# Spreading the weight quantiser of the last layer over the experts' chunks

## The chip, the cores and the metric

The kernel runs on all 8 cores of one Trainium2 chip. Each core does one sample of the batch and talks to no other core. The time of a run is that of its slowest core, in microseconds. TensorE (PE) multiplies, ScalarE (ACT) applies functions, VectorE (DVE) does elementwise work and reductions, GpSimd (POOL) helps with elementwise work, SyncE (SP) issues transfers. Each engine carries out its own list of instructions in order; semaphores tie the lists together.

## The reference, cut to what matters

```python
# layer 0, second half: a mixture of 8 experts, the best 2 of each row weighted by softmax
up   = einsum('bsd,end->bsen', y, W1)          # y: 512 rows x 128, W1: 8 experts x 352 x 128
gate = einsum('bsd,end->bsen', y, W2)
h    = silu(up) * gate
out  = einsum('bsen,emn->bsem', h, W3)
comb = einsum('bsem,bse->bsm', out, w_full)    # w_full: 8 weights per row, 6 of them zero
...
# layer 1, second half: a gated MLP on 4-bit values
def fp4_quant_dequant(x):                      # blocks of 16 along the last dim
    scale = maximum(max(abs(xb)) / 6, 1e-12)
    xn = xb / scale
    return GRID[searchsorted(MID, abs(xn))] * sign(xn) * scale
def fp4_linear(x, w):
    return einsum('bsk,nk->bsn', fp4_quant_dequant(x), fp4_quant_dequant(w))
out = fp4_linear(silu(fp4_linear(x, w_gate)) * fp4_linear(x, w_up), w_down)
```

The three weights w_gate, w_up (352 x 128) and w_down (128 x 352) do not depend on the input rows, so they can be quantised at any time before layer 1's second half.

## The kernel before, in words

The 512 rows of a core stay in on-chip memory all the way. The program runs through four stages: attention of layer 0 (16 heads), the experts of layer 0 (class `MoePhase`), attention of layer 1 (8 heads), the 4-bit MLP of layer 1 (`Fp4Phase`). The order of work in the stages is written out by hand; no scheduler moves it.

The experts. TensorE's list is: for each expert e from 0 to 7, `expert(e)`, then `finish(e - 1)`, and at the very end `finish(7)`. `expert(e)` has three chunks of 128, 128 and 96 hidden columns. A chunk has number n = 3e + c and is 6 matmuls of 512 columns (line 750: up and gate, each as a sum of three products of split values), written to bank n % 3 of `up` and of `gate`. `finish(e)` is 12 matmuls with W3 (line 767; the profile counts each as 2, so 24) into the bank `down`; only the first half of `finish(7)` goes to another bank, `misc`, and the second half to `down`.

ScalarE takes each chunk's silu (line 808), VectorE multiplies it with gate (`hidden`, line 877), and once per expert adds the weighted result to X (VectorE's `finish`, line 889, four instructions). VectorE's list for expert e is: three `hidden`, then other work, then `finish(e - 1)`.

The waits on which this turns:
- chunk n on TensorE waits for `hidden` of chunk n - 3, whose banks it takes;
- TensorE's `finish(e)` waits for the three `hidden` of e and for `down_read` >= e, that is for VectorE's `finish(e - 1)`, which empties the bank `down`;
- TensorE's `finish(7)` waits for `fp4.read` >= 3 in place of that, as the third weight has to have left the bank `misc`; its second half waits for VectorE's `finish(6)`.

The quantiser. Each of the three weights (`wg`, `wu`, `wd` in this order, one shared set of scratch tiles) passes eight steps, each waiting for the one before: 0 block maximum (line 336), 1 scale (338), 2 reciprocal (340), 3 product with the reciprocal (342), 4 absolute value on ScalarE (316), 5 and 6 rounding (344, 346), 7 product with the scale (349). Seven are VectorE's. Before the change VectorE does all of weight k in one block between the third `hidden` and `finish` of expert k + 2, and ScalarE does step 4 after its silus of that expert. When quantised, a weight is turned by three TensorE transposes (lines 943 and 946) into the bank `misc`, at the end of experts 4, 5 and 6, and ScalarE copies it out (lines 957, 959, 960), after the silus of the same expert. GpSimd scales the third weight after that (lines 1444, 1445).

GpSimd, between experts 0 and 4, subtracts to make the low parts of W1 and W2 of experts 4 to 7 (line 1368), and after the last of these clears and prepares tiles of layer 1 (lines 1360 to 1439).

Of the kernel before, what the change touches and what calls it, by code (L numbers as in the profile page):

```python
# [185 lines left out]
def wait(engine, semaphore, value):  # L186

    if value > 0:
        engine.wait_ge(semaphore, value)
# [19 lines left out]
class Clock:  # L209
# [8 lines left out]
    def keep(self, pe, bank, columns):  # L218
        pe.wait_ge(self.ready, 1)
        for first in range(0, columns, BANK):  # L220
            n = min(BANK, columns - first)
            self.nc.tensor.matmul(bank[:, 0:n], self.zeros[:, 0:P], self.zeros[:, 0:n], start=True, stop=True)  # L222
# [68 lines left out]
class Quantizer:  # L291
# [21 lines left out]
    def scalar(self, act, use, width):  # L313

        act.wait_ge(self.done, self.STEPS * use + self.SIZE)
        self.nc.scalar.activation(self.size[:, 0:width], self.z[:, 0:width], ACT.Abs, scale=LEAD)\
            .then_inc(self.done, 1)

    def vector(self, dve, use, n, out, x):
        v, width = self.nc.vector, x.shape[-1]  # L320
        blocks = width // FP4
        unit, inverse = self.unit[:, 0:blocks], self.inverse[:, 0:blocks]
        z, size = self.z[:, 0:width], self.size[:, 0:width]

        def split(a):
            return a.rearrange("p (n c) -> p n c", c=FP4)

        def each(a):
            return a.unsqueeze(2).broadcast_to([P, blocks, FP4])

        if n == self.SIZE:
            return

        wait(dve, self.done, self.STEPS * use + n)
        if n == 0:
            last = v.tensor_reduce(unit, split(x), AX.X, ALU.max, apply_absolute_value=True)
        if n == 1:
            last = v.tensor_scalar(unit, unit, 1.0 / 12.0, 0.5e-12, ALU.mult, ALU.max)
        if n == 2:
            last = v.reciprocal(inverse, unit)  # L340
        if n == 3:
            last = v.scalar_tensor_tensor(split(z), split(x), BELOW, each(inverse), ALU.mult, ALU.mult)
        if n == 5:
            last = v.scalar_tensor_tensor(z, size, WHOLES, z, ALU.max, ALU.add)
        if n == 6:
            last = v.scalar_tensor_tensor(z, size, WHOLES, z, ALU.max, ALU.subtract)
        if n == 7:

            last = v.scalar_tensor_tensor(split(out), split(z), -1.0, each(unit), ALU.mult, ALU.mult)
        last.then_inc(self.done, 1)  # L350
# [345 lines left out]
class MoePhase:  # L696
# [32 lines left out]
    def tensor(self, pe, fp4):  # L729
        nc, w, sem, ident = self.nc, self.w, self.sem, self.shared["ident"]  # L730

        keep, idle = self.shared["clock"].keep, self.shared["pv"]
        keep(pe, idle, 34 * BANK)
        for t in range(TB):
            pe.wait_ge(sem["yn_ready"], 1 + t // 2)
            last = nc.tensor.transpose(self.misc[:, t * P:(t + 1) * P], self.yn[:, t, :], ident[:, :])
        last.then_inc(sem["turned"], 1)
        def expert(e):
            pe.wait_ge(w["low_ready"], e + 1)
            for c in range(3):  # L740
                n = 3 * e + c

                wait(pe, sem["hid_ready"], n - 2)
                col = e * DE + c * P
                for out, k in ((self.up, 0), (self.gate, 1)):
                    for p, (weight, y) in enumerate(((w["high"], self.y_high), (w["low"], self.y_high),
                                                     (w["high"], self.y_low))):
                        if n == 0 and p == 2:
                            pe.wait_ge(sem["y_low_ready"], 1)
                        last = nc.tensor.matmul(out[0:CH[c], n % 3, :], weight[:, k, col:col + CH[c]], y[:, :],  # L750
                                                start=p == 0, stop=p == 2)
                last.then_inc(sem["ug_ready"], 1)

        def finish(e):
            if e == 0:
                pe.wait_ge(w["w3_scaled"], 6)
            pe.wait_ge(sem["hid_ready"], 3 * (e + 1))
            if e < E - 1:
                wait(pe, sem["down_read"], e)
            else:  # L760
                pe.wait_ge(fp4.read, 3)
            for t in range(TB):
                if e == E - 1 and t == TB // 2:
                    last.then_inc(sem["down_ready"], 1)
                    wait(pe, sem["down_read"], e)
                for c in range(3):
                    last = nc.tensor.matmul(self.down_bank(e, t)[:, t * D:(t + 1) * D],  # L767
                                            self.hid[0:CH[c], e % 2, c, t * P:(t + 1) * P],
                                            w["w3"][0:CH[c], c, e, :], start=c == 0, stop=c == 2)
            last.then_inc(sem["down_ready"], 1)  # L770

        keep(pe, idle, 2 * BANK)
        pe.wait_ge(sem["y_high_ready"], 1)
        for e in range(E):
            expert(e)
            if e == 0:

                pe.wait_ge(sem["yT_ready"], 1)
                pe.wait_ge(w["small_loaded"], 16 * w["SMALL"])
                for t in range(TB):  # L780
                    last = nc.tensor.matmul(self.misc[:, t * E:(t + 1) * E], self.yT[:, t * P:(t + 1) * P],
                                            w["router"][:, :], start=True, stop=True)
                last.then_inc(sem["routed"], 1)
            if e:
                finish(e - 1)
            if 0 <= e - 4 < 3:
                fp4.tensor(pe, e - 4)
        finish(E - 1)

    def scalar(self, act, fp4, later):  # L790

        nc, w, sem = self.nc, self.w, self.sem
        act.wait_ge(sem["turned"], 1)
        act.wait_ge(w["small_loaded"], 16 * w["SMALL"])
        nc.scalar.activation(self.y_high[:, :], self.misc, ACT.Copy, scale=w["rms"][:, 0:1])\  # L795
            .then_inc(sem["y_high_ready"], 1)
        nc.scalar.activation(self.yT[:, :], self.misc, ACT.Copy, scale=w["rms"][:, 0:1]).then_inc(sem["yT_ready"], 1)
        for e in range(E):
            if e == 1:
                act.wait_ge(sem["gap_ready"], 1)  # L800
                nc.scalar.activation(self.half[:, :], self.gap[:, :], ACT.Tanh, scale=0.5)\
                    .then_inc(sem["half_ready"], 1)
            for c in range(3):
                n = 3 * e + c
                act.wait_ge(sem["ug_ready"], n + 1)

                wait(act, sem["hid_ready"], n - 2)
                nc.scalar.activation(self.silu[0:CH[c], n % 3, :], self.up[0:CH[c], n % 3, :], ACT.Silu)\  # L808
                    .then_inc(sem["silu_ready"], 1)
            later(act, e)  # L810
            if 0 <= e - 2 < 3:
                fp4.sizes(act, e - 2)
            if 0 <= e - 4 < 3:
                fp4.scalar(act, e - 4)

    def vector(self, dve, fp4, later):

# [2 lines left out]
        steps = Steps(dve, sem["chain"])  # L820
# [50 lines left out]
        def hidden(e, c):  # L871
            n = 3 * e + c
            dve.wait_ge(sem["silu_ready"], n + 1)
            if c == 0:

                wait(dve, sem["down_ready"], e - 1)
            nc.vector.tensor_tensor(self.hid[0:CH[c], e % 2, c, :], self.silu[0:CH[c], n % 3, :],  # L877
                                    self.gate[0:CH[c], n % 3, :], ALU.mult).then_inc(sem["hid_ready"], 1)

        def finish(e):  # L880

# [12 lines left out]
        for e in range(E):  # L894
            for c in range(3):
                hidden(e, c)
            if e == 0:
                route()
            if 0 <= e - 2 < 3:
                fp4.vector(dve, e - 2)  # L900
            later(dve, e)
            if e:
                finish(e - 1)
# [16 lines left out]
class Fp4Weights:  # L920
# [6 lines left out]
        self.quantize = Quantizer(nc, lambda n, *a: sb("w4_" + n, *a), sem("w4_quantized"), 3 * D)  # L927
        self.turned, self.read = sem("w4_turned"), sem("w4_read")

    def vector(self, dve, n):  # L930
        raw = self.w[self.NAMES[n] + "_raw"]
        if n == 0:
            dve.wait_ge(self.w["raw_loaded"], 16 * 7)
        for step in range(Quantizer.STEPS):
            self.quantize.vector(dve, n, step, raw[:, :], raw[:, :])

    def tensor(self, pe, n):
        raw, ident = self.w[self.NAMES[n] + "_raw"], self.shared["ident"]
# [734 lines left out]
```

## Time and profile before

| | before |
|---|---|
| median of 3 runs | 254.01 us (253.34 to 254.05) |
| the profiled execution | 252.82 us |
| its span on the slowest core (core 3) | 250.8 us (all cores 248.6 to 250.8) |
| busy TensorE / VectorE / ScalarE / GpSimd | 222.3 / 155.5 / 108.2 / 64.1 us |
| the experts on core 3 | about 100 to 162 us |
| granted TensorE clock, mean of the cores | 0.937 to 0.951 |
| DMA, slices 18 to 39 of 40 (from 107 us on) | at most 4 GB/s |

The span is cut into 40 equal slices of 6.27 us in the profile's strips. All rows below are from core 3, the slowest, unless the group says otherwise. Instructions of TensorE overlap in its pipeline, so the distance from one group's start to the next group's start is a better length than its busy time; the granted clock is given as a part of full speed.

### The profile page before, as it was taken

The numbers are of one execution on the slowest core, as the hardware profiler recorded it, in microseconds if no ns is written. First come the engines' busy times: TensorE is split into PE (matmuls) and PEld (weight loads), VectorE is DVE, ScalarE is ACT, GpSimd is POOL, SyncE is SP. The second block draws the span as 40 slices with busy tenths as digits, with TensorE's granted clock in tenths as the row PEclk, the third lists the DMA queues.
The fourth block names the chain that finished last, engine by engine and source line by source line (L and its number), as shares of the span: only waits on it lengthen the run. The fifth ranks groups of instructions, "written<-read, shape, count | busy, mean of one in ns | idle before, by whom it ended". The sixth has DMA issues, their size and how long they took to land.

```text
span 250.8 us, 3595 instructions; the slowest of 8 cores (248.6 to 250.8 us)
## 1 busy us (share of the span) xinstructions
PE 222.3 (89%) x1178; PEld 140.4 (56%) x1178; DVE 155.5 (62%) x474; ACT 108.2 (43%) x205; POOL 64.1 (26%) x75
## 2 busy tenths in 40 slices
PE   7879398988959788899896999999989999889894
PEld 3537264655643353688685888845545457356363
DVE  1456944667850066395889747583698773526983
ACT  2547248576725431443330433206328750751340
POOL 7102702488962222431292001040000000101000
PEclk9995759999976999999999999999999997997999
DMA  5796050000000007200000000000000000000001
GB/s 125 176 314 168 13 220 1 0 3 0 3 0 3 0 20 200 77 0 3 1 0 0 3 0 0 3 0 1 0 0 4 0 3 0 0 0 3 0 0 42
DMA packets 7071, 8.69 MB, mean 35 GB/s; under 512 B 2399, under 2 KB 5407, under 8 KB 7054
## 3 DMA queue, kind: packets, MB, share of 16 engines
q1 hardware_dynamic: 6334, 7.68, 10.6%
q10 hardware_dynamic: 720, 0.79, 1.3%
q8 instruction: 10, 0.16, 0.3%
q14 instruction: 7, 0.06, 0.1%
HBM read 8.20 MB, written 0.26 MB: 34 GB/s over the span
## 4 chain that ended last, share of the span: by engine, by line
PE 62%; DVE 20%; ACT 10%; issue 4%; DMA 2%; POOL 1%; DVEq 0%; ACTq 0%
PE banks L750 10%; PE banks L487 7%; PE banks L504 7%; PE banks L767 7%; PE banks L469 6%; PE banks L222 6%; PE banks L451 4%; PE banks L520 3%; ACT a_pt L582 2%; PE banks L473 2%; ACT c_pt L582 2%; DMA X<-in_x 2%; PE banks L1564 2%; DVE maxparts L652 1%; DVE maxparts L650 1%
## 5 line engine op out<-in xcount | busy, mean ns | idle before, releaser
L222 PE MATMUL banks<-zeros_bf 128*128 128x512 bf16 x165 | 41.4, 396 | 1.4 <-POOL zeros_bf L1371 1.4
L469 PE MATMUL banks<-head_keys,qs 128*128 128x512 f32 (+2 forms) x96 | 37.5, 435 | 2.3 <-issue 1.2
L637 DVE CUSTOM_DVE_ANT_0 sums<-banks,mask 128x256 bf16<-128x256 f32 (+2 forms) x64 | 28.4, 487 | 16.3 <-PE banks L469 15.9
L487 PE MATMUL banks<-qs,head_keys 128*128 128x512 f32 (+2 forms) x96 | 33.1, 404 | 3.4 <-ACT a_pt L582 1.9
L582 ACT ACTIVATE a_pt<-banks 128x384 f32<-128x384 f32 (+1 forms) x48 | 23.8, 530 | 10.2 <-PE banks L487 9.8
L487 PEld LDWEIGHTS banks<-qs,head_keys 128*128 128x128 f32 x96 | 17.6, 208 | 18.1 <-ACT a_pt L582 8.4
L222 PEld LDWEIGHTS banks<-zeros_bf 128*128 128x128 bf16 x165 | 15.9, 101 | 20.5 <-issue 4.9
L469 PEld LDWEIGHTS banks<-head_keys,qs 128*128 128x128 f32 x96 | 18.5, 207 | 12.3 <-issue 10.2
L767 PE MATMUL banks<-w,moe_hid 128*128 128x128 f32 (+1 forms) x192 | 22.9, 276 | 2.9 <-DVE X L889 2.9
L767 PEld LDWEIGHTS banks<-w,moe_hid 128*128 128x128 f32 (+1 forms) x192 | 22.4, 191 | 4.4 <-issue 3.7
L640 DVE TENSOR_REDUCE c_negmax<-banks 128x1 f32<-128x512 f32 x32 | 20.9, 686 | 5.7 <-PE banks L469 5.6
L582 ACT ACTIVATE c_pt<-banks 128x512 f32<-128x512 f32 x32 | 17.7, 600 | 10.8 <-PE banks L487 10.4
L877 DVE TENSOR_TENSOR moe_hid<-moe_silu,banks 128x512 f32<-128x512 f32 (+1 forms) x24 | 15.8, 684 | 10.4 <-ACT moe_silu L808 7.6
L808 ACT ACTIVATE moe_silu<-banks 128x512 f32<-128x512 f32 (+1 forms) x24 | 14.1, 594 | 18.0 <-PE banks L750 15.6
L1368 POOL TENSOR_TENSOR w_low<-w_raw,w_high 128x704 fp32r<-128x704 f32 x8 | 13.4, 1683 | 32.4 <-ACT w_high L1514 32.4
L750 PE MATMUL banks<-moe_y_high,w_high 128*128 128x512 f32 (+1 forms) x48 | 19.6, 409 | 0.3 <-ACT moe_y_high L795 0.3
L750 PE MATMUL banks<-moe_y_low,w_high 128*128 128x512 f32 (+1 forms) x48 | 19.1, 397 | 0.6 <-DVE moe_y_low L842 0.6
L750 PE MATMUL banks<-moe_y_high,w_low 128*128 128x512 f32 (+1 forms) x48 | 18.9, 394 | 0.0
L692 POOL TENSOR_SCALAR_AFFINE_SELECT a_pt<-a_pt 128x512 f32<-128x512 f32 x16 | 10.0, 635 | 27.8 <-ACT a_pt L582 27.8
L265 POOL TENSOR_TENSOR f_rstd<-f_mv,power 128x2 f32<-128x2 f32 x2 | 1.5, 727 | 60.4 <-DVE f_mv L256 60.4
L672 DVE RECIPROCAL rec<-banks 128x16 f32<-128x16 f32 (+1 forms) x7 | 1.7, 241 | 20.4 <-PE banks L512 12.9
L504 PE MATMUL banks<-a_pt,a_vaug 128*32 128x512 f32 (+3 forms) x128 | 12.4, 474 | 1.0 <-POOL a_pt L692 1.0
(215 smaller groups left out, 343.6 us busy)
## 6 DMA issues: line engine op xcount, KB each, us to landing
w_raw<-in_W1T SPq DMA_DIRECT2D x2, 704.0 KB, 6.7
w_raw<-in_W2T SPq DMA_DIRECT2D x2, 704.0 KB, 9.8
w<-in_W3T SPq DMA_DIRECT2D x2, 512.0 KB, 11.7
wv_wide<-in_Wv SPq DMA_DIRECT2D x1, 512.0 KB, 4.8
bv_wide<-in_bv SPq DMA_DIRECT2D x1, 512.0 KB, 5.7
a_pt<-in_wmod ACTq DMA_DIRECT2D x1, 384.0 KB, 9.9
w<-in_W3T SPq DMA_DIRECT2D x1, 384.0 KB, 13.3
X<-in_x SPq DMA_DIRECT2D x1, 256.0 KB, 4.2
```

The lines of the kernel that those rows point to most:

```text
L222: self.nc.tensor.matmul(bank[:, 0:n], self.zeros[:, 0:P], self.zeros[:, 0:n], start=True, stop=True)
L469: last = nc.tensor.matmul(bank[:, c:c + att.keys(q)], qs[:, s, q * P:(q + 1) * P], self.head_keys(h)[:, 0:att.keys(q)], start=True, stop=True)
L487: last = nc.tensor.matmul(bank[:, c:c + S - first], self.head_keys(h)[:, kb * P:(kb + 1) * P], qs[:, s, first:S], start=True, stop=True)
L504: last = nc.tensor.matmul(pv[SPARE * h:SPARE * (h + 1), first:S], self.vaug[:, kb, 4 * g + h, :], pt[:, g % 2, h, c:c + S - first], start= ...
L582: nc.scalar.activation(sh["pt"][:, g % 2, h % 4, start:start + width], self.transposed_bank(n)[0][:, 0:width], ACT.Exp)\
L637: last = nc.vector.tensor_tensor_reduce(sums, bank[:, c:c + keys], sh["mask"][:, S - keys:S], 1.0, LOWEST, ALU.add, ALU.max, top)
L640: last = nc.vector.tensor_reduce(top, bank[:, c:c + keys], AX.X, ALU.max)
L750: last = nc.tensor.matmul(out[0:CH[c], n % 3, :], weight[:, k, col:col + CH[c]], y[:, :], start=p == 0, stop=p == 2)
L767: last = nc.tensor.matmul(self.down_bank(e, t)[:, t * D:(t + 1) * D], self.hid[0:CH[c], e % 2, c, t * P:(t + 1) * P], w["w3"][0:CH[c], c, ...
L808: nc.scalar.activation(self.silu[0:CH[c], n % 3, :], self.up[0:CH[c], n % 3, :], ACT.Silu)\
L877: nc.vector.tensor_tensor(self.hid[0:CH[c], e % 2, c, :], self.silu[0:CH[c], n % 3, :], self.gate[0:CH[c], n % 3, :], ALU.mult).then_inc(s ...
L1368: nc.gpsimd.tensor_tensor(m["low"][:, :, cols], m["raw"][:, :, raw], m["high"][:, :, cols].bitcast(F32), ALU.subtract).then_inc(ready["low ...
```

## The change

Each weight's steps are spread over five chunks, counted from chunk 6 (the first of expert 2): steps 0, 1 and 2 after the first chunk's `hidden`, then 3, 5, 6 and 7 after one `hidden` each. Step 4, ScalarE's, stands after the silu of the chunk that follows step 3. The next weight begins in the sixth chunk. So weight 0 takes chunks 6 to 10, weight 1 chunks 11 to 15, weight 2 chunks 16 to 20; chunk 20 is the last of expert 6. The transposes and the copies out of `misc` go from experts 4, 5, 6 to experts 4, 6, 7.

```diff
@@ TensorE's list
-            if 0 <= e - 4 < 3:
-                fp4.tensor(pe, e - 4)
+            if e in fp4.TURNS:
+                fp4.tensor(pe, fp4.TURNS.index(e))
@@ ScalarE's list, in the loop over chunks
                 nc.scalar.activation(self.silu[0:CH[c], n % 3, :], self.up[0:CH[c], n % 3, :], ACT.Silu)\
                     .then_inc(sem["silu_ready"], 1)
+                for weight, step in fp4.steps(n - 1):
+                    if step == Quantizer.SIZE - 1:
+                        fp4.sizes(act, weight)
             later(act, e)
-            if 0 <= e - 2 < 3:
-                fp4.sizes(act, e - 2)
-            if 0 <= e - 4 < 3:
-                fp4.scalar(act, e - 4)
+            if e in fp4.TURNS:
+                fp4.scalar(act, fp4.TURNS.index(e))
@@ VectorE's hidden(e, c)
+            for weight, step in fp4.steps(n):
+                fp4.vector(dve, weight, step)
@@ VectorE's loop over experts
-            if 0 <= e - 2 < 3:
-                fp4.vector(dve, e - 2)
@@ Fp4Weights
+    FIRST_CHUNK = 6
+    PIECES = ((0, 1, 2), (3,), (5,), (6,), (7,))
+
+    TURNS = (4, 6, 7)
+
+    def steps(self, chunk):
+
+        n, piece = divmod(chunk - self.FIRST_CHUNK, len(self.PIECES))
+        return [(n, step) for step in self.PIECES[piece]] if 0 <= n < len(self.NAMES) else []
+
```

VectorE's list before, from the `hidden` of expert 2 (moe_hid) to `finish(1)` (the row that writes X); the rows between them are the block of the first weight:

```order
L877 TENSOR_TENSOR moe_hid<-moe_silu,banks 128x512 x2
L877 TENSOR_TENSOR moe_hid<-moe_silu,banks 96x512
L336 TENSOR_REDUCE w_unit<-wg_raw 128x24
L338 TENSOR_SCALAR w_unit<-w_unit 128x24
L340 RECIPROCAL w_inverse<-w_unit 128x24
L342 SCALAR_TENSOR_TENSOR w_z<-wg_raw,w_inverse 128x384
L344 SCALAR_TENSOR_TENSOR w_z<-w_size,w_z 128x384
L346 SCALAR_TENSOR_TENSOR w_z<-w_size,w_z 128x384
L349 SCALAR_TENSOR_TENSOR wg_raw<-w_z,w_unit 128x384
L889 SCALAR_TENSOR_TENSOR X<-banks,moe_share,X 128x128 x4
```

VectorE's list now, the same place (lines 878 and 892 are 877 and 889 of before):

```order
L878 TENSOR_TENSOR moe_hid<-moe_silu,banks 128x512
L336 TENSOR_REDUCE w_unit<-wg_raw 128x24
L338 TENSOR_SCALAR w_unit<-w_unit 128x24
L340 RECIPROCAL w_inverse<-w_unit 128x24
L878 TENSOR_TENSOR moe_hid<-moe_silu,banks 128x512
L342 SCALAR_TENSOR_TENSOR w_z<-wg_raw,w_inverse 128x384
L878 TENSOR_TENSOR moe_hid<-moe_silu,banks 96x512
L344 SCALAR_TENSOR_TENSOR w_z<-w_size,w_z 128x384
L892 SCALAR_TENSOR_TENSOR X<-banks,moe_share,X 128x128 x4
```

Two of the seven steps have moved behind `finish(1)`, four ahead of the second or third `hidden`, and one step still stands between the third `hidden` and `finish(1)`.

VectorE's list now, one expert on, from the second `hidden` of expert 3 over `finish(2)` to the second `hidden` of expert 4:

```order
L878 TENSOR_TENSOR moe_hid<-moe_silu,banks 128x512
L349 SCALAR_TENSOR_TENSOR wg_raw<-w_z,w_unit 128x384
L878 TENSOR_TENSOR moe_hid<-moe_silu,banks 96x512
L336 TENSOR_REDUCE w_unit<-wu_raw 128x24
L338 TENSOR_SCALAR w_unit<-w_unit 128x24
L340 RECIPROCAL w_inverse<-w_unit 128x24
L892 SCALAR_TENSOR_TENSOR X<-banks,moe_share,X 128x128 x4
L878 TENSOR_TENSOR moe_hid<-moe_silu,banks 128x512
L342 SCALAR_TENSOR_TENSOR w_z<-wu_raw,w_inverse 128x384
L878 TENSOR_TENSOR moe_hid<-moe_silu,banks 128x512
```

Here the first three steps of the second weight stand ahead of `finish(2)`, where all seven stood before.

TensorE's list before, from the last matmul of expert 7 to layer 1 (line 222 fills the time with products of zeros, line 441 is the first work of layer 1):

```order
L750 MATMUL banks<-moe_y_high,w_high 96x512
L750 MATMUL banks<-moe_y_high,w_low 96x512
L750 MATMUL banks<-moe_y_low,w_high 96x512
L767 MATMUL banks<-w,moe_hid 128x128 x24
L222 MATMUL banks<-zeros_bf 128x512 x38
```

TensorE's list now, the same place:

```order
L750 MATMUL banks<-moe_y_low,w_high 96x512
L767 MATMUL banks<-w,moe_hid 128x128 x12
L956 MATMUL banks<-ident,wd_raw 128x128 x2
L956 MATMUL banks<-ident,wd_raw 96x128
L767 MATMUL banks<-w,moe_hid 128x128 x12
L222 MATMUL banks<-zeros_bf 128x512 x38
```

The transposes of the third weight now stand between `finish(6)` and `finish(7)`, and with them the wait of `finish(7)` for ScalarE's copies out of `misc`.

## Rows read from the trace of the kernel before

**Rows 1.** Waits, 95 to 162 us: waiter <- awaited: us in total, times, longest.

```profile
PE banks L767 <- DVE X L889: 2.9, 2, 2.2
```

**Rows 2.** Timeline, TensorE: start us, duration us, engine, line, operation, count [idle before].

```profile
110.73 2.84 PE L767 MATMUL banks<-w,moe_hid 128*128 128x128 f32 x24
...
117.61 2.84 PE L767 MATMUL banks<-w,moe_hid 128*128 128x128 f32 x24
...
125.33 2.92 PE L767 MATMUL banks<-w,moe_hid 128*128 128x128 f32 x24 [0.69 <-DVE X L889]
...
134.61 2.92 PE L767 MATMUL banks<-w,moe_hid 128*128 128x128 f32 x24 [2.20 <-DVE X L889]
...
141.89 2.84 PE L767 MATMUL banks<-w,moe_hid 128*128 128x128 f32 x24
...
149.06 2.84 PE L767 MATMUL banks<-w,moe_hid 128*128 128x128 f32 x24
...
156.28 5.66 PE L767 MATMUL banks<-w,moe_hid 128*128 128x128 f32 x48
```

**Rows 3.** Timeline, VectorE.

```profile
113.68 1.13 DVE L889 SCALAR_TENSOR_TENSOR X<-banks,moe_share,X 128x128 f32<-128x128 f32 x4 [0.98 <-PE banks L767]
115.69 0.69 DVE L877 TENSOR_TENSOR moe_hid<-moe_silu,banks 128x512 f32<-128x512 f32 x1 [0.89 <-DVE X L889]
...
118.43 0.68 DVE L877 TENSOR_TENSOR moe_hid<-moe_silu,banks 96x512 f32<-96x512 f32 x1 [0.71 <-ACT moe_silu L808]
...
123.00 0.56 DVE L346 SCALAR_TENSOR_TENSOR w_z<-w_size,w_z 128x384 f32<-128x384 f32 x1
...
124.07 1.12 DVE L889 SCALAR_TENSOR_TENSOR X<-banks,moe_share,X 128x128 f32<-128x128 f32 x4
...
127.60 1.57 DVE L338 TENSOR_SCALAR w_unit<-w_unit 128x24 f32<-128x24 f32 x1
...
131.29 0.98 DVE L346 SCALAR_TENSOR_TENSOR w_z<-w_size,w_z 128x384 f32<-128x384 f32 x1
...
133.35 1.11 DVE L889 SCALAR_TENSOR_TENSOR X<-banks,moe_share,X 128x128 f32<-128x128 f32 x4
...
136.84 0.18 DVE L338 TENSOR_SCALAR w_unit<-w_unit 128x22 f32<-128x22 f32 x1
...
152.74 1.11 DVE L889 SCALAR_TENSOR_TENSOR X<-banks,moe_share,X 128x128 f32<-128x128 f32 x4
```

**Rows 4.** Timeline, GpSimd, during expert 3 and after it.

```profile
126.03 1.68 POOL L1368 TENSOR_TENSOR w_low<-w_raw,w_high 128x704 fp32r<-128x704 f32 x1 [5.18 <-ACT w_high L1514]
127.66 0.94 POOL L1360 MEMSET maxparts<- 128x1024 f32 x1
...
130.72 1.13 POOL L1435 TENSOR_TENSOR c_heads<-ident,mods 128x256 f32<-128x256 f32 x1
...
132.96 0.54 POOL L1439 COPY c_heads<-ident 128x16 f32<-128x16 f32 x1
```

**Rows 5.** Timeline, ScalarE, the third weight out of the bank misc.

```profile
152.26 0.38 ACT L959 ACTIVATE wdT<-banks 128x256 f32<-128x256 f32 x1 [2.42 <-PE banks L946]
152.54 0.27 ACT L960 ACTIVATE wdT<-banks 96x128 f32<-96x128 f32 x1
```

**Rows 6.** Timeline, VectorE and TensorE, end of the experts.

```profile
161.98 0.61 DVE L889 SCALAR_TENSOR_TENSOR X<-banks,moe_share,X 128x128 f32<-128x128 f32 x2 [0.81 <-PE banks L767]
...
161.78 8.37 PE L222 MATMUL banks<-zeros_bf 128*128 128x512 bf16 x38
```

**Rows 7.** Windows of TensorE, core 3: us, busy, granted clock, DMA share, GB/s.

```profile
225.00:230.00 5.00, 5.00 (x23) 0.66 0.01 3
```

**Rows 8.** Core 5: its span, the start of layer 1, one window.

```profile
core 5: 248.6 us, clock 0.945
...
158.89 8.37 PE L222 MATMUL banks<-zeros_bf 128*128 128x512 bf16 x38
...
205.00:210.00 5.00, 5.00 (x30) 0.61 0.00 0
```

More of the change, by code:

```diff
@@ L928, in __init__, with vector @@
         self.turned, self.read = sem("w4_turned"), sem("w4_read")
-    def vector(self, dve, n):
+    FIRST_CHUNK = 6
[4 more added lines that the diff above has]
+        return [(n, step) for step in self.PIECES[piece]] if 0 <= n < len(self.NAMES) else []
+    def vector(self, dve, n, step):
         raw = self.w[self.NAMES[n] + "_raw"]
-        if n == 0:
+        if n == 0 and step == 0:
             dve.wait_ge(self.w["raw_loaded"], 16 * 7)
-        for step in range(Quantizer.STEPS):
-            self.quantize.vector(dve, n, step, raw[:, :], raw[:, :])
+        self.quantize.vector(dve, n, step, raw[:, :], raw[:, :])
     def tensor(self, pe, n):
```

## The prediction, made before the changed kernel was run

> **What bounds the kernel now.** I first read the chain of waits over the experts. It runs through TensorE except around experts 2 and 3, where it goes through VectorE. The table of waits then gives TensorE's idle time in this stage: 2.9 us in two waits, both of line 767 (`finish`) for VectorE's X row, the longer 2.2 us [rows 1]. TensorE waits for VectorE nowhere else in the stage. The timeline shows the two places: `finish(2)` begins after 0.69 us of waiting and `finish(3)` after 2.20 us [rows 2]. VectorE's `finish(1)` begins at 124.07 and `finish(2)` at 133.35 [rows 3]; each had been ready for some time, but stood behind a whole block of seven quantising steps. The third block, in expert 4, delays nobody, since `finish(4)` shows no wait. So the first two blocks set the end of the stage, and the third is hidden.
>
> **What goes.** Pipelined matmuls are best measured from start to start. The seven groups of line 767 give 6.88, 7.72, 9.28, 7.28, 7.17 and 7.22 us, together 45.55 us from `finish(0)` at 110.73 to `finish(6)` at 156.28 [rows 2]. An expert without a wait and without transposes takes 6.88; the last two, with transposes and no wait, take 7.17 and 7.22, so 7.20. With no waits the new list gives 6.88 three times, 7.20 (first weight's transposes), 6.88 (expert 5 has none), 7.20 (second weight's): 41.92 us. That is 3.63 us less. About 0.3 of it is the third weight's transposes, which come back below; the rest is more than the 2.9 us of the table, as a wait also drains the matmul pipeline.
>
> **Does VectorE keep up?** Take times from the start of `finish(1)`, 117.61 before, and 6.88 us per expert after it. The third `hidden` begins 0.82 later (118.43) and lasts 0.68; the first `hidden` of expert 2 began at 115.69 [rows 3], 2.01 after `finish(0)`'s X row at 113.68. Per expert VectorE has three `hidden` of 0.69 and four X instructions in 1.13, some 3.2 us. A weight's steps are five of about 0.56 (the full-width ones), a scale of 0.18 and a reciprocal of some 0.3 (an estimate, between these two), so 3.3 us; three weights over five experts add 2.0 us per expert. 5.2 of 6.88 us: it fits, where a whole block in one expert gave 3.2 + 3.3 plus a wait for ScalarE, with 1.1 to 1.4 more in the first two blocks.
>
> The single places: a piece of one step, 0.56, lies in the gap in which VectorE waits for the next silu (0.71 ahead of the third `hidden`) and costs nothing. The piece of three steps, about 1.05, is longer than one gap; it makes the next `hidden` some 0.4 late. What waits for that? TensorE's chunk three further on, about 5.5 us after (three chunks and a `finish`), and ScalarE's silu of the same chunk: no cost. ScalarE's step 4 stands behind the silu after step 3's chunk, 0.5 us in ScalarE's gaps. In expert 6 the last step stands ahead of the two folds that already push `finish(5)` to 152.74; it would end at 153.85 + 0.56, while TensorE asks for it at 156.28: hidden, with 1.9 us to spare. No transfer is moved, and SP's queue is untouched; the weights landed long before (no traffic to speak of from 107 us on, and the first block now starts near 116).
>
> **The place that is tight: the second weight's first piece and GpSimd.** It stands ahead of `finish(2)`, while GpSimd is in its longest run: the low part from 126.03, a memset from 127.66, and so on without a pause to 133.50 [rows 4]. The scale step, 0.18 when GpSimd is quiet, took 1.57 from 127.60, and the rounding step 0.98 in place of 0.56 from 131.29, beside GpSimd's 130.72 row [rows 3, 4]. In the new list the third `hidden` of expert 3 ends near 117.61 + 6.88 + 1.50 = 125.99, the maximum near 126.5, and the scale step then starts beside the low part. If it ends when GpSimd lets it go before, at 129.17, the reciprocal and `finish(2)` (1.12) end near 130.6. TensorE wants `finish(2)` done for `finish(3)` at 117.61 + 2 x 6.88 = 131.37, less a release of about 0.14 (133.35 + 1.11 to 134.61). It is met with 0.6 us to spare. If it is let go when the low part ends (127.71) the spare time is 2.1 us; if only at 133.50, the wait is 3.7 us (the third rival). I take no cost, as 129.17 is what the row shows.
>
> The Trainium skill's page "SBUF — State Buffer", section "Who interferes with whom", says that of a VectorE instruction in a two-port mode and a GpSimd instruction the later one is fully blocked, and that a VectorE instruction with two SBUF inputs is blocked by a GpSimd one that reads SBUF. The stretched rows agree with both; by the rule the scale step may slip in between any two of GpSimd's instructions, and the sum stays the same.
>
> **What is added at the end.** `finish(7)` waits until ScalarE has copied the third weight out of `misc`. Before, the transposes ran after `finish(5)`, and this wait had been met one expert earlier. Now the series `finish(6)`, transposes, copies, `finish(7)` is on the path, and only VectorE's `finish(6)` goes on beside it. From the start of `finish(5)` at 149.06 [rows 2] to the end of the copies at 152.54 + 0.27 = 152.81 [rows 5] it was 3.75 us. With 0.14 for TensorE's release, `finish(7)` starts 3.89 after `finish(6)`. From the start of a `finish` to its X row takes 2.95 (110.73 to 113.68). So the last X row begins 6.84, with a little for the split 6.9 us after `finish(6)`; before it was 161.98 - 156.28 = 5.70 [rows 2, 6]. Cost 1.2 us, from 1.0 (release as short as nothing) to 1.4. GpSimd's scaling of this weight moves with it, into time in which GpSimd had nothing to do. Layer 1 begins with 38 zero matmuls right behind `finish(7)` [rows 6] and with VectorE's statistics of X, and both move with it.
>
> **Sum.** -3.63 + 1.2 = -2.4 us. From the profiled execution's 252.82 that is 250.4. Its 252.82 is 1.2 under the median of the runs shown, 254.01; so I put the median at 254.01 - 2.4 = 251.6 us. A change under 0.3% (0.8 us) can't be told from none.
>
> **The rivals.**
> 1. *The clock in layer 1 gives part of it back.* Core 3's granted clock falls to 0.66 in 225 to 230 us [rows 7]. Core 5 starts layer 1 2.89 us ahead of core 3 (158.89 against 161.78), yet ends only 2.2 ahead (248.6 against the span of 250.8): 89.7 us against 89.0, and its clock is 0.61 at 205 to 210 [rows 6, 8]. The change moves core 3 to 159.4, near where core 5 is. With core 5's pattern 0.7 of the gain is lost: 252.3; with both drops in one run, 1.4: 253.0. Against it: core 3 has a drop of its own already, and the slowest of eight cores is taken either way. Core 5's pattern I hold inside the forecast's spread; a loss of 1.0 or more is this rival.
> 2. *The tail costs more, or one wait stays.* If the second weight's steps, delayed by GpSimd (0.42 and more each), pile up in expert 4, or `finish(3)` waits 1 us, the time is near 252.6. For it: two stretched rows. Against: 2.4 us of room in the following expert.
> 3. *GpSimd holds the scale step for its whole run.* The place is expert 3's last piece. Held until 133.50, with the reciprocal and `finish(2)` 134.9, against 131.23: TensorE waits 3.7 us, the sum is +1.3, the time 255.3, slower than before. It decides from a release later than 129.8. Against it: the scale step was let go at 129.17, with GpSimd in the middle of the run.
> 4. *More is gained.* If the clock falls the other way, 250.5 or less.
>
> **How the numbers follow.** The forecast (250.9 to 252.4) 0.68; clock gives back 1 us or more (252.5 to 253.2) 0.13; one wait or a longer tail (252.2 to 253.4) 0.09; GpSimd, slower, 0.04; more gained 0.06. The range 250.5 to 253.1 leaves out some 2 in 10. Faster by over 0.3% (under 253.25) 0.89; within it, from the upper ends of rivals 1 and 2, 0.06; slower 0.05.
>
> **What would show it.** Right: the waits of line 767 for X gone or under 0.3 us together; starts of line 767 6.88 apart, 7.2 after transposes; one new wait of TensorE, ahead of `finish(7)`, for ScalarE's wd copy, of about 0.6 to 0.9 us; the 38 zero matmuls on core 3 beginning 2.4 us earlier if it enters the experts at the same time. Wrong: a wait of `finish(3)` for X over 0.5 us with the scale step stretched past 129.8; a wait before `finish(7)` above 1.2 us; or layer 1 longer than 89.7 us on the slowest core.

## The result, and the profile after

| | before | changed |
|---|---|---|
| median | 253.08 us (11 runs) | 252.05 us (11 runs) |
| ratio of the times | | 0.9944, interval 0.9919 to 0.9969 |
| profiled execution, span | 252.82, 250.8 us | 250.7, 248.7 us |
| slowest core of it | core 3 | core 7 |
| experts, `finish(0)` to the zero matmuls | 51.05 us | 48.50 us |
| layer 1, zero matmuls to the end, slowest core | 89.0 us | 91.0 us |

The change makes the kernel faster by 0.56%, or 1.4 us; 2.4 us were forecast. The runs of one kernel spread over some 0.7% (250.63 to 252.26 us and 252.26 to 254.12 us), so the interval counts and not the profiled pair. All ratios leave out runs in which the cores of one die took longer at a lower clock than those of the other, as in the one of 274.53 us; so a difference by the ratio and one by the medians are not quite the same, and below it is said which is meant.

Which part of the program gave what is read from the places where a core enters and leaves the experts. TensorE's timeline of core 7, the slowest, in the changed kernel (columns as in [rows 2]):

```profile
109.18 2.84 PE L767 MATMUL banks<-w,moe_hid 128*128 128x128 f32 x24
116.05 2.84 PE L767 MATMUL banks<-w,moe_hid 128*128 128x128 f32 x24
...
129.80 2.84 PE L767 MATMUL banks<-w,moe_hid 128*128 128x128 f32 x24
...
136.99 2.84 PE L767 MATMUL banks<-w,moe_hid 128*128 128x128 f32 x24
...
151.04 2.84 PE L767 MATMUL banks<-w,moe_hid 128*128 128x128 f32 x24
153.71 0.49 PE L956 MATMUL banks<-ident,wd_raw 128*128 128x128 f32 x3
154.93 2.92 PE L767 MATMUL banks<-w,moe_hid 128*128 128x128 f32 x24 [0.73 <-ACT wdT L970]
157.68 8.37 PE L222 MATMUL banks<-zeros_bf 128*128 128x512 bf16 x38
```

Against [rows 2] the 0.69 and the 2.20 are gone, and from `finish(0)` to `finish(6)` it is 41.86 us in place of 45.55. A new wait stands ahead of `finish(7)`, 0.73 us, for the third weight's copy. The whole stage is 48.50 or 48.51 us on six cores, against 50.94 to 51.05 us on the like of before: 2.55 us less. (On the two other cores of each, the trace lacks the first of the 38 zero matmuls, and the stage seems 0.22 us longer, the length of one.) The span fell by 2.1 us: core 7 came into the experts 1.55 us earlier than core 3 had (109.18 against 110.73), ahead of all that the change touches; the stage gave 2.55; and layer 1 took 2.0 back (248.7 - 157.68 = 91.0 against 250.8 - 161.78 = 89.0 [rows 6]).

Layer 1 was not touched. What differs there is the clock. Windows of TensorE in the changed kernel, core 7 (us, busy, granted clock, DMA share, GB/s):

```profile
183.00:190.00 7.00, 7.00 (x17) 0.52 0.01 4
207.00:210.50 3.50, 3.50 (x13) 0.53 0.00 0
224.00:228.00 4.00, 4.00 (x10) 0.57 0.02 4
```

The last two have their like in the kernel before [rows 7, 8]. The first does not: at the same place in layer 1, core 3 of before, 4.1 us later, shows full clock:

```profile
187.00:190.00 3.00, 2.92 (x11) 1.00 0.02 5
190.00:193.00 3.00, 2.58 (x11) 1.00 0.01 3
```

In windows of 0.25 us over all cores, this early low stretch, some 25 us into layer 1, is on all eight cores of the changed kernel: for about 6.9 us on cores 0, 1, 2, 4, 5 and 7, for about 3.4 us on cores 3 and 6. In the kernel before it is on core 2 alone, for about 3.4 us. Measured from the zero matmuls to the core's end, layer 1 is 90.8 to 91.0 us long on the six, 88.5 and 88.8 on the two, and 88.3 to 89.7 on the cores of before.

What TensorE does there, core 7 of the changed kernel:

```profile
179.06 1.25 PE L469 MATMUL banks<-head_keys,qs 128*128 128x512 f32 x3
181.03 0.66 PE L473 MATMUL banks<-identr,maxparts 128*128 128x128 f32 x4 [0.73 <-DVE maxparts L652]
181.53 0.45 PE L469 MATMUL banks<-head_keys,qs 128*128 128x512 f32 x1
181.91 0.73 PE L451 MATMUL banks<-parts,c_places 32*128 32x512 f32 x2
182.57 0.51 PE L469 MATMUL banks<-head_keys,qs 128*128 128x512 f32 x1
182.91 0.73 PE L487 MATMUL banks<-qs,head_keys 128*128 128x512 f32 x2
183.57 1.21 PE L451 MATMUL banks<-parts,c_places 32*128 32x512 f32 x2
```

It waits 0.73 us for the first maxima of layer 1, does a few short and narrow matmuls (line 451 fills 32 of 128 rows), and from 183.25 on everything takes nearly twice as long: the second line 451 pair 1.21 us, the first 0.73. The kernel before has the same thin place with the same 0.73 us, but its clock holds, and the second line 451 pair takes 0.73 us like the first (core 3):

```profile
185.12 0.67 PE L473 MATMUL banks<-identr,maxparts 128*128 128x128 f32 x4 [0.73 <-DVE maxparts L652]
187.57 0.73 PE L451 MATMUL banks<-parts,c_places 32*128 32x512 f32 x2
```

### The profile page after: what moved, and what is told of

The parts are those of the page before. It is cut to its first block, busy times and chain, and to the rows that moved or that the text cites. A ratio compares the mean times of both kernels' runs of the same rounds, so it can differ in the third digit from the quotient of the medians.

```text
span 248.7 us, 3595 instructions; the slowest of 8 cores (244.4 to 248.7 us)
## 1 busy us (share of the span) xinstructions
PE 223.8 (90%) x1178; PEld 141.8 (57%) x1178; DVE 153.6 (62%) x474; ACT 108.5 (44%) x205; POOL 62.9 (25%) x75
## 4 chain that ended last, share of the span: by engine, by line
PE 73%; DVE 13%; ACT 8%; issue 3%; POOL 1%; DVEq 0%; ACTq 0%; POOLq 0%
PE banks L750 13%; PE banks L767 9%; PE banks L222 9%; PE banks L487 8%; PE banks L469 7%; PE banks L504 7%; PE banks L451 5%; PE banks L520 3%; ACT a_pt L582 2%; PE banks L473 2%; PE banks L1020 2%; PE banks L454 1%; PE banks L1574 1%; DVE maxparts L652 1%; ACT c_pt L582 1%
## 5 line engine op out<-in xcount | busy, mean ns | idle before, releaser
L222 PE MATMUL banks<-zeros_bf 128*128 128x512 bf16 x165 | 42.2, 401 | 1.4 <-POOL zeros_bf L1381 1.4
L469 PE MATMUL banks<-head_keys,qs 128*128 128x512 f32 (+2 forms) x96 | 39.2, 455 | 2.1 <-DVE qs L621 1.0
L487 PE MATMUL banks<-qs,head_keys 128*128 128x512 f32 (+2 forms) x96 | 33.7, 411 | 2.9 <-ACT a_pt L582 2.1
L469 PEld LDWEIGHTS banks<-head_keys,qs 128*128 128x128 f32 x96 | 19.8, 222 | 12.4 <-issue 10.0
L892 DVE SCALAR_TENSOR_TENSOR X<-banks,moe_share,X 128x128 f32<-128x128 f32 x32 | 9.0, 340 | 6.7 <-PE banks L767 6.7
## 6 DMA issues: line engine op xcount, KB each, us to landing
w_raw<-in_W2T SPq DMA_DIRECT2D x2, 704.0 KB, 10.5
```

The costliest lines, as they stand in the source:

```text
L469: last = nc.tensor.matmul(bank[:, c:c + att.keys(q)], qs[:, s, q * P:(q + 1) * P], self.head_keys(h)[:, 0:att.keys(q)], start=True, stop=True)
L487: last = nc.tensor.matmul(bank[:, c:c + S - first], self.head_keys(h)[:, kb * P:(kb + 1) * P], qs[:, s, first:S], start=True, stop=True)
```

## Theories

A, the moment: layer 1's thin place brings the lower clock only when it falls badly against something that runs on its own. The stage's 2.55 us moved the thin place from a good moment to a bad one. Then any other shift of the same place moves the low stretch too, in either kernel, and filling the thin place takes it away.

B, the order: the new order of work in the experts makes layer 1 slower in itself (by what TensorE or the other engines did before it). Then the loss goes with the order, not with the moment, and a shift changes nothing but its own length.

A second question is the sum itself: the price of the late transposes.

## The experiments

**Filling the thin place.** In TensorE's list of the changed kernel, ahead of the merge of maxima:

```diff
+                if k[0] == 0 and not att.causal:
+                    slot.wait_free(pe)
+                    sh["clock"].keep(pe, bank, 3 * BANK)
```

> The changed kernel with 3 zero matmuls of 512 columns put into TensorE's wait (0.73 us in the changed kernel's trace) ahead of the first merge of maxima in layer 1. Nothing else differs. Theory A (the changed kernel gained 2.55 us in the experts on every core, but entered layer 1 at another moment with respect to the clock, and so fell to the lower clock some 25 us into layer 1, for 6.8 us on six cores, where before only one core did): with the gap filled the granted clock stays 1.00 from 15 to 35 us into layer 1, layer 1 (from the 38 zero matmuls to the end) takes 88.5 to 89.7 us in place of 91.0, and the time is 1 to 2 us below the changed kernel's, about 2.5 us below the kernel before. Theory B (layer 1's extra time has another cause than this gap): the low stretch stays and the time is that of the changed kernel, 1.0 to 1.4 us below the kernel before.

Measured: 249.92 us, ratio 0.9855 (0.9816 to 0.9894) to the kernel before. Core 6, the slowest of the profiled execution (line numbers are 3 higher):

```profile
179.50 1.25 PE L472 MATMUL banks<-head_keys,qs 128*128 128x512 f32 x3
180.59 0.82 PE L222 MATMUL banks<-zeros_bf 128*128 128x512 bf16 x3
181.47 0.66 PE L476 MATMUL banks<-identr,maxparts 128*128 128x128 f32 x4
```

```profile
183.00:190.00 7.00, 6.50 (x24) 1.00 0.01 4
207.00:210.50 3.50, 2.59 (x10) 1.00 0.00 0
```

The three zero matmuls lie inside the wait and cost nothing, the clock is 1.00 where it was 0.52, and no core has the early stretch. Layer 1 takes 87.9 to 88.2 us on all eight. By the ratios this is 2.2 us less than the changed kernel and 3.7 us less than the kernel before. That is 1.1 us more than the stage's 2.55 (the interval of the ratio is 1.0 us to either side), where about 2.5 were expected in all: the stretch at 207, which cores of the kernel before have too, is gone as well. Why it went is not shown.

**The same fill in the kernel before.** The same three lines, with nothing of the change.

> The kernel before with the 3 zero matmuls ahead of the first merge of maxima in layer 1, that is the fill without the change. If the fill only takes back what the change had lost to the clock in layer 1, it gives little here, as before only one core in eight was slowed at that place: 0 to 1 us less than the kernel before. If the fill is worth about 2 us by itself whatever stands before it, because it also takes away the low stretch some 48 us into layer 1 (cores 0, 3, 4 and 5 had one before, none has one with the fill), the time falls by 1.5 to 2.2 us, and the change plus fill is the sum of two independent gains, 2.5 and 1.

Measured: 253.50 us, ratio 0.9998 (0.9971 to 1.0025). Nothing. The stretch some 48 us into layer 1 stays on cores 2, 3 and 6. The first case of the expectation holds: the fill is not a gain of its own of 2 us, it gives back what the change loses in layer 1. The mean granted clock of all cores is a little higher with it (0.951 against 0.947), but the slowest core gains nothing. So the 3.7 us of the run above are not the sum of two gains that stand by themselves (2.55 and 0); the last 1.1 us, if it is real, came only with both edits.

**Layer 1 a little later, in the kernel before.**

```diff
-        self.keep = {"HT": (22 if causal else 38) * BANK,
+        self.keep = {"HT": (22 if causal else 42) * BANK,
```

> The kernel before with 42 in place of 38 zero matmuls at the start of layer 1, which puts layer 1's first work 0.87 us later and changes nothing else. Theory A (the moment counts): the low stretches of layer 1 move; a low stretch some 25 us into layer 1 may appear on most cores, and the time rises by more than 0.9 us, to +2 or +3. Theory B (the order in the experts counts): the time rises by 0.9 us at most and layer 1's low stretches are those of before, on one core in eight at that place.

Measured: 255.38 us, ratio 1.0077 (1.0050 to 1.0104), +1.95 us for 0.87 us of added zero matmuls. The early low stretch is there on 6 of 8 cores, in a kernel whose experts are those of before. Core 4, the slowest, and under it for comparison core 1 of the kernel with 12 more zero matmuls (the next experiment):

```profile
187.50:194.50 7.00, 7.00 (x18) 0.51 0.00 1
```

```profile
180.00:195.00 15.00, 13.78 (x58) 1.00 0.01 2
209.75:213.00 3.25, 3.25 (x13) 0.50 0.00 0
```

Theory B has no room for the first of these. More zero matmuls are not the cause in themselves either: in the next two experiments they take the stretch away from most cores or from all.

**Layer 1 back at the moment of before, in the changed kernel.** The same number, 38, made 50: 2.60 us more.

> The changed kernel with 50 in place of 38 zero matmuls at the start of layer 1, 2.60 us more, so that layer 1's first work is back at the moment of before. Theory A: layer 1 after this fill is as before (no low stretch 25 us in, on 7 of 8 cores), and the time is that of the kernel before, within 0.5 us. Theory B: layer 1 keeps its extra 1.3 to 2 us, and the time is 1.3 to 2 us above the kernel before.

Measured: 252.89 us, ratio 0.9991 (0.9965 to 1.0017). The early stretch is on 2 of 8 cores, for 3.5 us, and layer 1 less the 2.60 us takes 88.1 to 89.5 us. The changed kernel with 2.6 us thrown away is as fast as the kernel before, and only 0.8 us (medians) or 1.2 us (ratios) slower than without them. Theory B, which asked for 1.3 to 2 us above the kernel before, is out.

**Half way.** 38 made 44: 1.30 us more.

> The changed kernel with 44 in place of 38 zero matmuls at the start of layer 1, 1.30 us more: half way to the moment of before. Theory A (the moment at which layer 1 begins decides whether its thin place brings the low clock): the cost need not be 1.30 us; if the low stretch 25 us into layer 1 is on fewer cores than the 8 in the changed kernel, the time is less than 1.3 us above the changed kernel's, possibly equal to it, at 0.994 to 0.998 of before. Theory B (the new order as such makes layer 1 slower): 1.3 us on top, 0.9995 of before.

Measured: 253.12 us, ratio 0.9982 (0.9942 to 1.0022): by the ratios 1.0 us above the changed kernel, by the medians 1.07; the interval doesn't tell this from 1.30, and so not theory A from B. The profile says more than the time. Core 0:

```profile
183.00:190.00 7.00, 6.49 (x23) 1.00 0.01 4
207.00:214.00 7.00, 6.45 (x20) 0.51 0.00 0
```

No core has the early stretch, which theory B would keep. All eight have the one at about 50 us into layer 1 (six in the changed kernel): for 7 us on cores 0 and 2, for 10.5 us on core 6. Layer 1 less the 1.30 us takes 89.0 to 89.6 us on seven cores and 91.9 us on core 6, so part of the loss has moved to another place in layer 1.

**Transposes where they were.** The changed kernel with the steps spread, but:

```diff
-    TURNS = (4, 6, 7)
+    TURNS = (4, 5, 6)
```

> The changed kernel with the transposes of the three weights after experts 4, 5 and 6, as before the change, in place of 4, 6 and 7. The steps stay spread. Step theory (the transposes and copies between finish(6) and finish(7) cost 1.2 us, and the third weight is ready 0.5 us before TensorE turns it in expert 6): TensorE's 0.7 us wait ahead of finish(7) goes, the experts from finish(0) to the zero matmuls take 47.3 us (51.05 before, 48.50 in the changed kernel). Theory A (the clock in layer 1 depends on the moment at which it begins): layer 1 does not take 91.0 us on most cores any more, as the moment is 3.7 us earlier than before and not 2.5; its low stretches change place. Theory B (layer 1 is longer for a reason within the new order): layer 1 keeps its 91.0 us and the time is just 1.2 us below the changed kernel's.

Measured: 249.43 us, ratio 0.9869 (0.9831 to 0.9907). Core 4, the slowest: the wait is gone, `finish(6)` and `finish(7)` are one group again, and VectorE has the third weight done at 146.94, before TensorE turns it at 147.67:

```profile
146.42 0.52 DVE L349 SCALAR_TENSOR_TENSOR wd_raw<-w_z,w_unit 128x352 f32<-128x352 f32 x1
```

```profile
144.99 2.84 PE L767 MATMUL banks<-w,moe_hid 128*128 128x128 f32 x24
147.67 0.49 PE L956 MATMUL banks<-ident,wd_raw 128*128 128x128 f32 x3
...
152.21 5.66 PE L767 MATMUL banks<-w,moe_hid 128*128 128x128 f32 x48
```

The stage takes 47.71 us: 0.79 less than 48.50. I had written 47.3, which was wrong by a slip: the transposes' own 0.33 us stay in the stage wherever they stand, so of the tail's 1.14 us only 0.8 can go. The time fell by 1.9 us against the changed kernel by the ratios (2.6 by the medians; the two intervals together leave about 0.8 to 3.0), so it is probably more than the 0.8: the moment of layer 1 is another one, the early stretch is on 2 of 8 cores, and layer 1 takes 88.3 to 89.6 us. This agrees with theory A, and here no zero matmul was added.

**Both.** Transposes after 4, 5, 6 and the three zero matmuls.

> The changed kernel with transposes after experts 4, 5 and 6 and with the 3 zero matmuls in layer 1's gap: both edits that gave time alone. If the stage's gain is passed on whole once layer 1 keeps its clock, this is 0.8 us below the changed kernel with the fill alone (0.986 of before), so about 0.982 of the kernel before, 4.4 us less. If the clock in layer 1 has another low stretch to give for another moment of entry, it stays at 0.986.

Measured: 249.75 us, ratio 0.9874 (0.9827 to 0.9920). That is nearer to the second case, 0.986, than to 0.982, which lies just outside the interval. The stage has its 47.71 us, the early stretch is gone, and layer 1 is 88.2 to 88.4 us on seven cores. The eighth, core 7, is the slowest at 247.1 us, with another low stretch, from 204.75 to 215.0, and 89.6 us of layer 1. With one such core in eight the slowest core gains nothing from the edit's last 0.8 us. I have one profile of it, so how often this happens stays open.

**And the narrow matmuls.** The same, with two zero matmuls more ahead of each group of narrow ones (line 520).

```diff
             if kind == "OT":
+                if not att.causal:
+                    slot.wait_free(pe)
+                    sh["clock"].keep(pe, bank, 2 * BANK)
                 pe.wait_ge(sem["ot_ready"], sum(k) + 1)
```

> As e6_turns_fill, with 2 more zero matmuls ahead of each of the two groups of 32 narrow matmuls (line 520) in layer 1, where TensorE waits 0.56 us for ScalarE the second time and not at all the first. If the low stretch that all cores show behind the second group comes from too little work around it, it goes or becomes rarer, and the time falls by up to 1.2 us against e6_turns_fill; if the narrow matmuls alone bring it, the time rises by 0.2 to 0.4 us.

Measured: 249.15 us, ratio 0.9824 (0.9774 to 0.9874). All eight cores still have the 3.4 us stretch after the second group, so the fill does not cure that one, and neither case of the expectation came: the stretch stayed, and the time did not rise. No core has one around 205. The interval overlaps that of both edits without it (249.75), so I call it the best median and not a proven gain. By the ratios it is faster than the kernel before by 4.5 us and than the changed kernel by 3.0.

## Why the prediction was right, and where it missed

**What bounds, and what goes: right.** Both waits of line 767 for X are gone. From `finish(0)` to `finish(6)` the list takes 41.86 us, forecast 41.92.

**VectorE keeps up: right.** TensorE has no wait for VectorE left in the stage but the one at its start.

**The tight place: right, with a little more room than forecast.** The changed kernel, VectorE and then GpSimd, core 7:

```profile
124.93 2.69 DVE L338 TENSOR_SCALAR w_unit<-w_unit 128x24 f32<-128x24 f32 x1
127.66 0.30 DVE L340 RECIPROCAL w_inverse<-w_unit 128x24 f32<-128x24 f32 x1
127.87 1.03 DVE L892 SCALAR_TENSOR_TENSOR X<-banks,moe_share,X 128x128 f32<-128x128 f32 x4
```

```profile
124.47 1.68 POOL L1378 TENSOR_TENSOR w_low<-w_raw,w_high 128x704 fp32r<-128x704 f32 x1 [4.62 <-ACT w_high L1524]
126.10 0.95 POOL L1370 MEMSET maxparts<- 128x1024 f32 x1
...
127.52 0.54 POOL L1315 TENSOR_SCALAR c_wqk<-c_wqk 128x128 f32<-128x128 f32 x1
```

A step of 0.18 us takes 2.69. It was let go at 127.62, in GpSimd's run just where it had been let go before (127.60 + 1.57 [rows 3], which is 11.56 us after `finish(1)`; now 11.57). `finish(2)` was done at 128.90 and TensorE took `finish(3)` at 129.80; less the 0.14 us of a release, 0.76 us were spare, 0.6 forecast. Rival 3 needed a release later than that by more than the spare time; it did not come. The trace doesn't tell why GpSimd's three memsets did not let the step in, and no run here tried it. By the rule from the Trainium skill's page "SBUF — State Buffer", section "Who interferes with whom", the step could have gone in when the low part ended, at 126.15; it did not, and there the measurement decides. [rows 3, 4] had shown this already: the low part ended at 127.71 and the step was held to 129.17, so these rows did not agree with the rule as fully as the prediction says.

**The tail: right.** `finish(7)` begins 154.93 - 151.04 = 3.89 us after `finish(6)`, forecast 3.89, and the last X row 6.84 us after it, forecast 6.84 to 6.9:

```profile
154.24 0.38 ACT L969 ACTIVATE wdT<-banks 128x256 f32<-128x256 f32 x1 [2.41 <-PE banks L956]
154.52 0.27 ACT L970 ACTIVATE wdT<-banks 96x128 f32<-96x128 f32 x1
...
157.88 0.61 DVE L892 SCALAR_TENSOR_TENSOR X<-banks,moe_share,X 128x128 f32<-128x128 f32 x2 [0.66 <-PE banks L767]
```

The stage as a whole: -2.55 us, forecast -2.4.

**"Layer 1 begins ... and both move with it": wrong.** This is the step that failed. It put layer 1 at a change of zero. It moved, but grew by 2.0 us on the slowest core of the profiled pair, and 1.1 us of the stage's 2.55 is lost in the time (1.4 by the ratio). The prediction's own sign of being wrong, layer 1 longer than 89.7 us on the slowest core, was met: 91.0. Rival 1 had named the layer's clock, with a chance of 0.13 for a loss of 1 us or more, and a loss of that size came; but for it rival 1 counted on the stretches at 205 and 225 us that [rows 7, 8] show. What came was a third one, 25 us into layer 1, of which the trace of before had one example, on core 2, that I passed over since that core was not the slowest. The four shifts (+0.87 before, +1.30 and +2.60 after, -0.79 after) and the two fills show that it goes with the moment and not with the order. Their profiles are one execution each, but the mean granted clock of all cores over the runs of the ratios agrees: 0.939 for the changed kernel, 0.944 and 0.947 delayed by 1.30 and 2.60 us, 0.945 with the stage 0.79 us shorter, 0.953 with the fill; 0.948 for the kernel before, 0.941 delayed by 0.87 us.

The moment does not count from the core's start. In the kernel delayed by 0.87 us, cores 1 and 2 entered layer 1 at 156.44 and 156.31 us of their spans, and the first has the early stretch, the second not. What fits better is the distance to the core's own last low stretch in layer 0, which lies ahead of all that the change touches. Cores 7 and 1 of the changed kernel:

```profile
74.00:77.50 3.50, 3.50 (x12) 0.51 0.02 5
183.25:190.25 7.00, 7.00 (x17) 0.51 0.01 4
```

```profile
70.00:73.50 3.50, 3.50 (x14) 0.51 0.02 5
179.25:186.25 7.00, 7.00 (x17) 0.51 0.01 4
```

They entered layer 1 at 157.68 and 153.60 us, but on both the early stretch begins 109.25 us after the last one of layer 0 began, and so it does, to the 0.25 us of the windows, on all six cores where it is long. From that start to the zero matmuls it is 83.4 to 83.8 us on these six, and 85.8 to 86.4 us on six of the eight cores of before: the 2.55 us of the stage. This is a reading of the traces and no experiment: what on the clock's side keeps this distance, and why cores 1 and 2 above differ, stays open.

The time of 252.05 us lies in the range of 250.5 to 253.1, and inside the forecast's own 250.9 to 252.4; but the difference to its own kernel before was 1.4 us by the ratio, and not the 2.4 of the sum. That the time fits so well is in part luck: the sum was taken from 254.01 us, the median of 3 runs, where 11 runs gave 253.08. From there it would have said 250.7, inside the range but below the forecast, so the high start made up for most of the missing 1 us.

## What to carry to other kernels

A wait taken out in one stage moves all that follows, and where a later stage has a thin place for TensorE, a move of 1 or 2 us can cost or give about as much as the wait itself, as here: compare the granted clock of all cores stage by stage, and do not judge an edit by the slowest core's total alone. Look ahead of time for thin places (a wait of even 0.7 us beside short or narrow matmuls) and try a few matmuls of zeros in the wait; here they cost nothing (the next group begins 1.97 us after the one before with them and without), though they gave nothing in the kernel before. When work is spread out to take it from one engine's path, leave the last hand-over where it has slack: moving the third weight's transposes one expert later cost 0.8 us that the spreading didn't need.

## What the hardware showed that I had not expected

- 0.65 us of zero matmuls in a 0.73 us wait (three of 512 columns) decided over up to 6.9 us at half the clock, worth 2.2 us by the ratios.
- 0.87 us of added matmuls at full clock cost 1.95 us, and 2.60 us of them in the changed kernel 0.8 to 1.2 us.
- A scale step on 24 columns (0.18 us on 22 columns with GpSimd quiet) took 2.69 us beside GpSimd's subtraction and three memsets.
- The early low stretch began 109.25 us after the core's last one in layer 0 on six cores that entered layer 1 up to 4.3 us apart.
